# Edge sums of a relation layer by chunks of 128 edges, with the gathered rows stationary and VectorE adding up

### What does this kernel compute?

```python
x = _layernorm(x + L0(...))
weight = einsum('rb,bio->rio', w_comp, bases)      # 32 relations, 8 bases of 512 x 512
h_rel  = einsum('ni,rio->rno', x, weight)
msg    = h_rel[etype, src] * norm
out    = segment_sum(msg, dst, num_segments=n_nodes) + h_bias
x = _layernorm(x + out)
```

### Which lines change?

Windows are given up. Every tile takes 20 slots of one chunk each. In a slot the gathered rows are stationary, in four pieces of 128 features, and the chunk's 128 coefficients (8 bases x 16 destinations, counted from the chunk's first destination) are the moving columns, so that the sum comes out with features on the partitions. VectorE adds the bank to YT at the chunk's position, which it reads from a table into a register. Five buffers hold gathered rows, four banks the slots' sums, three buffers YT; GpSimd zeroes YT. The 32 base products of a tile stand in one block behind the next tile's fifth slot (share is 32). Rarely used extra trips serve chunks that span more than 16 destinations or exceed 20 slots. The loops over tiles are unrolled; the table of windows goes, one of positions comes.

```diff
+    SL = -(-(-(-E // (P * NT)) + 2) // 4) * 4
+    RG = 5
...
+            def gather(T, j, first):
+                q, r = divmod(SL * T + j, RG)
+                if r == 0:
+                    pool.tensor_copy(idx[:, q % 2, :], ed[:, 0, ds(first + j, RG)]).then_inc(s["rg_idx"], 1)
+                    pool.wait_ge(s["rg_idx"], q + 1)
+                if q:
+                    pool.wait_ge(s["rg_ps"], SL * T + j - RG + 1)
...
+                pool.indirect_dma_start(G[:, r, :], None, x1_dram,
+                                        bass.IndirectOffsetOnAxis(ap=idx[:, q % 2, r:r + 1], axis=0)
+                                        ).then_inc(s["rg_in%d" % r], 16)
...
-            pe.wait_ge(s["base_in"], 16 * (BS + 1))
...
+            def slot(T, j):
+                q, r = divmod(SL * T + j, RG)
+                B, jj = divmod(SL * T + j, 4)
+                if jj == 0:
+                    pe.wait_ge(s["rg_coef"], B + 1)
+                pe.wait_ge(s["rg_in%d" % r], 16 * (q + 1))
+                if B:
+                    pe.wait_ge(s["rg_acc"], SL * T + j - 3)
                 for k in range(KC):
+                    last = mm(bank(jj)[:, k * P:(k + 1) * P], G[:, r, k * P:(k + 1) * P], CO[:, B % 2, jj, :])
+                last.then_inc(s["rg_ps"], 1)
...
+            def times_bases(T, lo, hi):
+                if lo == 0:
+                    pe.wait_ge(s["rg_acc"], SL * T + SL)
+                    if T == 0:
+                        pe.wait_ge(s["base_in"], 16 * BS)
+                    if T >= 2:
+                        pe.wait_ge(s["rel_read"], T - 1)
+                for n in range(lo, hi):
+                    b, k = divmod(n, KC)
+                    last = mm(bank(4 + T % 2)[0:TR, :], YT[T % 3][:, k * BS + b, 0:TR], bases[:, b, k, :],
+                              n == 0, n == BS * KC - 1)
...
+            share = BS * KC
+            for T in range(NT):
+                for j in range(SL):
+                    slot(T, j)
+                    if T and j >= 4 and (j - 4) * share < BS * KC:
+                        times_bases(T - 1, (j - 4) * share, min((j - 3) * share, BS * KC))
...
-            dve.wait_ge(s["base_in"], 16 * (BS + 1))
...
+            def coefficients(T, b, first):
+                B = SL // 4 * T + b
...
+                dve.tensor_tensor(OH, niota[:, :].unsqueeze(1).broadcast_to([P, 4, WD]),
+                                  nd[:, T % 2, ds(c, 4)].unsqueeze(2).broadcast_to([P, 4, WD]),
+                                  ALU.is_equal).then_inc(s["rg_oh"], 1)
+                dve.wait_ge(s["rg_oh"], B + 1)
+                dve.tensor_tensor(CO[:, B % 2].rearrange("p j (b n) -> p j b n", b=BS),
+                                  OH.unsqueeze(2).broadcast_to([P, 4, BS, WD]),
+                                  coef[:, ds(c, 4), :].unsqueeze(3).broadcast_to([P, 4, BS, WD]),
+                                  ALU.mult).then_inc(s["rg_coef"], 1)
...
+            def accumulate(T, j, first):
+                pos = dve.value_load(tabp[0:1, ds(CHP * T + j + first, 1)], min_val=0, max_val=TR)
+                to = YT[T % 3][:, :, ds(pos, WD)]
+                if j == 0:
+                    dve.wait_ge(s["yt_zero"], T + 1)
+                dve.wait_ge(s["rg_ps"], SL * T + j + 1)
+                if SL * T + j:
+                    dve.wait_ge(s["rg_acc"], SL * T + j)
+                dve.tensor_tensor(to, to, bank(j % 4).rearrange("p (r n) -> p r n", n=WD), ALU.add
+                                  ).then_inc(s["rg_acc"], 1)
...
+            for T in range(NT):
+                for b in range(SL // 4):
+                    if b < SL // 4 - 1:
+                        coefficients(T, b + 1, first)
+                    for j in range(4 * b, 4 * b + 4):
+                        accumulate(T, j, first)
+                    if b == 1 and T >= 2:
+                        finish(T - 2)
...
+            finish(NT - 2)
             finish(NT - 1)
```

### What does the profiler show before the change?

How to read it: one execution, slowest core, us unless ns; L and a number is a source line. 1 busy time by engine, 2 the same in 40 slices (tenths; PEclk the granted TensorE clock), 3 DMA queues, 4 the chain that set the end, 5 groups by cost and what they waited for, 6 DMA issues and landing times. The chain is left out here.

```text
span 2720.7 us, 38738 instructions
## 1 busy us (share of the span) xinstructions
PE 2431.9 (89%) x12160; PEld 1757.5 (65%) x12161; DVE 1122.2 (41%) x2458; ACT 799.8 (29%) x1415; POOL 489.2 (18%) x583
## 2 busy tenths in 40 slices
PE   1778599999989999989999998999997799999998
PEld 0677388886568887658888666888854344444443
DVE  7778734334543333554333454333354111121111
ACT  0111244442234444114444212444411111121111
POOL 4556550000000000000000000000000634445441
PEclk9988699999999999999999999999999899999999
DMA  1211010011000003000001200000241633444431
GB/s 21 83 28 29 3 15 12 12 53 57 23 25 12 8 4 105 12 28 13 12 12 35 72 20 27 12 4 12 94 131 38 190 101 102 129 123 128 116 107 42
DMA packets 88460, 139.36 MB, mean 51 GB/s; under 512 B 21104, under 2 KB 46601, under 8 KB 88182
## 3 DMA queue, kind: packets, MB, share of 16 engines
q0 software_dynamic: 25376, 66.25, 9.1%
q1 hardware_dynamic: 62965, 71.68, 9.0%
HBM read 122.12 MB, written 18.08 MB: 52 GB/s over the span
## 5 line engine op out<-in xcount | busy, mean ns | idle before, releaser
L769 PE MATMUL ps<-hbuf 128*125 128x125 bf16 (+2 forms) x4100 | 753.6, 342 | 97.7 <-DVE hbuf L1416 42.8
L769 PEld LDWEIGHTS ps<-hbuf 128*125 128x125 bf16 (+2 forms) x4100 | 527.3, 176 | 233.7 <-issue 129.0
L1331 DVE CUSTOM_DVE_ANT_0 hbuf<-ps,arena 125x1250 f32<-125x1250 f32 x160 | 233.4, 1459 | 334.7 <-PE ps L769 334.7
L569 POOL CAST idx<-ed 128x4 int32 x80 | 17.1, 214 | 1891.2 <-issue 1724.1
L655 ACT ACTIVATE hbuf<-hbuf,small 125x1250 f32<-125x1250 f32 x160 | 214.2, 1339 | 340.9 <-DVE small L1336 340.9
L769 PE MATMUL ps<-arena 128*125 128x512 f32 x640 | 277.3, 594 | 9.0 <-ACT arena L739 9.0
L558 POOL DMA_INDIRECT hbuf<-x_dram,idx x250 | 247.9, 992 | 117.6 <-POOL idx L569 62.0
L769 PE MATMUL ps<-y_hi,w_hi 128*128 128x500 f32 (+1 forms) x576 | 214.2, 372 | 13.2 <-DVE y_lo L1260 11.0
L769 PEld LDWEIGHTS ps<-arena 128*125 128x125 f32 x640 | 119.4, 188 | 161.0 <-issue 149.6
L667 ACT ACTIVATE hbuf<-ps 125x1250 f32<-125x1250 f32 x160 | 194.6, 1216 | 45.2 <-PE ps L934 44.4
L769 PE MATMUL ps<-y_hi,w_lo 128*128 128x500 f32 (+1 forms) x576 | 206.1, 358 | 0.0
(11 more groups left out here) (177 smaller groups left out, 2745.5 us busy)
## 6 DMA issues: line engine op xcount, KB each, us to landing
xs<-x_dram SPq DMA_DIRECT2D x4, 2500.0 KB
x_dram<-xs SPq DMA_DIRECT2D x40, 250.0 KB
w<-in_L_gnn_m_w SPq DMA_DIRECT2D x8, 1024.0 KB
arena<-in_L_gnn_bases SPq DMA_DIRECT2D x8, 1024.0 KB
hbuf<-in_L_gnn_wq SPq DMA_DIRECT2D x16, 256.0 KB
hbuf<-in_L_gnn_wk SPq DMA_DIRECT2D x16, 256.0 KB
hbuf<-in_L_gnn_wv SPq DMA_DIRECT2D x16, 256.0 KB
w<-in_L_gnn_wo SPq DMA_DIRECT2D x4, 1024.0 KB
```

Of the source, the lines that this page charges most:

```text
L569: pool.tensor_copy(idx[:, st, :], ed[:, 0, ds(first, RU)]).then_inc(s["rg_idx"], 1)
L769: return pe.matmul(o_, l_, r_, start=start, stop=stop)
L1331: dve.tensor_tensor_reduce(out=S[0:TR, t % 2], in0=ps_s[0:TR, 0:N], in1=Lb[:, t, :], scale=1.0, scalar=-3.0e38, op0=ALU.add, op1=ALU.max, ...
```

### What were the times without the change?

| what | value |
|---|---|
| median of 3 runs | 2717.94 us (2717.93 to 2720.56) |
| the profiled execution | span 2720.7 us (the slowest of the three runs took 2720.56 us) |
| TensorE busy over the span | 2431.9 us (89%) |
| VectorE, ScalarE, GpSimd busy | 1122.2, 799.8, 489.2 us |
| relation layer, about 2130 us to the end | 591 us |

### What was predicted before the run?

TensorE was taken to bound the relation layer before the change, VectorE and GpSimd the edge slots after it. Savings of 40 us over ten tiles, 10 at the layer's start and 3 in setup gave 2718 - 53 = 2665 us, range 2618 to 2712.

### What happened to the run time?

Run time went up by 0.67%.

The changed kernel is slower by 0.7%: 2737.25 us (2734.94 to 2739.68) against 2717.93 us, a ratio of 1.0067 (95% interval 1.0053 to 1.0081). The profiled execution took 2736.95 us, with a span of 2735.1 us. The prediction was 2665 us, faster.

A forecast was written before the change was run, and what follows sets the result against it.

The forecast's parts named there:

- The tile comes to 28.6 + 25.7 = 54.3 us.: Relation layer: one tile's base products at 28.6 us plus its edge slots at 25.7 us, from 59 us before.
- The 25.7 us for edges: Relation layer: a tile's 20 slots paced by VectorE and GpSimd, not TensorE, about 25 to 26 us.
- 1.15 was taken: VectorE in the relation layer: add, quarter of the coefficients and semaphores, estimated at 1.15 us a slot.
- about 1.3 was taken: GpSimd in the relation layer: one gather a slot, 0.99 us, about 1.3 us with its gaps.
- the prediction took 40: Relation layer: the saving over ten tiles, taken as 40 us.
- 37 to 48 us less: Relation layer: the range of the saving over ten tiles, of which 40 us was taken.
- 244 products: Relation layer before the change: edge products of 512 columns, counted within a tile's other 30.5 us.
- VectorE's backlog: Relation layer: part of it and five gathers hidden behind the base products, giving about 25 to 26 us a tile.
- The 10 us at the start of the layer: Ahead of the first edge product: VectorE and TensorE no longer wait for the last bases, 10 us less.
- The 3 us for a shorter table setup: Start of the kernel: a shorter table setup saves perhaps 3 us.
- 125 ns was taken: TensorE edge products: eight records a slot at 125 ns each, 1.0 us a slot.
- The rival feared most: Relation layer: slot chain unhidden at 1.8 us, tile 28.6 + 36 us, about 2760 us; chance of slower 0.11.

### Why was the prediction wrong?

**The main cause.** At each tile's end the changed kernel empties its own pipeline: GpSimd waits for the tile's last slot before it gathers for the next tile, and VectorE makes the next tile's first coefficients only after its last add and 2.2 to 2.6 us of register loads and branches. TensorE idles 5.6 to 6.3 us at each of nine boundaries, 52 us. With both engines running on over the boundary (and the extra trips, none of which these edges take, left out) the kernel took 2683.66 us instead of 2737.25 us, 1.3% less than before the change; from the first edge product to the end it was 567.1 us instead of 613.7, and 599.0 before the change. With GpSimd alone running on it was 612.1 us, with VectorE and TensorE alone 617.9 us: the gap at a boundary is then still 5.3 and 5.7 us on average instead of 5.8, so the two chains end within about half a microsecond of each other, and either one alone holds the boundary.

**The step that failed: "The tile comes to 28.6 + 25.7 = 54.3 us."** The 28.6 us are the 32 base products with their idle time. The 25.7 us for edges added up rates per slot and took the slots of one tile to follow those of the other without a break. Edges measured 33.0 us a tile, 7.3 us more. Without the drain, with both engines running on, they measured 27.6 us (a tile of 55.1 us less the block of 27.5), so 5.4 of the 7.3 us are the boundary, a term that the sum put at nothing, and 1.9 us are left. The wait on GpSimd stands in the changed code, ahead of trips that never run with these edges.

The rates per slot were close. On VectorE adds follow one another at 0.92 us and the coefficients of four slots put in 0.99 us (adds at 2326.10 and 2328.01 us with them between), which gives an estimate of 1.17 us a slot, where 1.15 was taken. On GpSimd gathers follow one another at 1.25 us, but with the copy of the indices ahead of every fifth one, which the sum has no term for, five take 7.36 us (2314.94 to 2322.30 us): 1.47 us each, where about 1.3 was taken. Over the fifteen slots of a tile that are not ready behind the block this is an estimate of 2.6 us, enough for the 1.9 us. Without the drain the layer was 31.9 us shorter than before the change (599.0 less 567.1), where the prediction took 40. Two readings in its text don't follow from its rows: 591 us over ten tiles less 54.3 us a tile gives 48 us, and no sum gives the lower end of "37 to 48 us less"; and its 244 products are those of all ten tiles, not of one.

**A second part was mis-sized.** Part of VectorE's backlog was counted as hidden behind the block of base products. But the layer norm of an earlier tile was placed behind the adds of slots 4 to 7, just after the block, where VectorE is needed; TensorE waited 1.8 to 2.6 us for it. With the norm one group of slots earlier the kernel took 2722.80 us, with the boundaries as they were; the two mends together were not run.

**The 10 us at the start of the layer did not come.** They were taken off because VectorE no longer waits for the last bases. TensorE's wait ahead of the first edge product did fall, from 22.24 to 18.67 us, but no further, because it passed from the coefficients to the gathered rows: the coefficients were made at 2118.95 us and the first product began at 2121.37 us. The 3.6 us don't show in the time, since the network ahead ended 3.2 us later in this profile (2102.70 us, before 2099.52 us), and the first product had begun at 2121.75 us before the change. The 3 us for a shorter table setup came at first: the first one-hot of the counting stage started at 70.77 us instead of 76.07 us. These 5 us were gone again by the layer, in code that was not touched; what took them stays open, and the start of the layer spread over 7.7 us among profiles of kernels alike up to there.

**What was right.** Base products stayed at 27.5 us a tile. Transposes and ScalarE's copies left the path. Edge records cost 116 ns in a burst (4.63 us for 40), where 125 ns was taken. The rival feared most, a chain of 1.8 us a slot because of a register load ahead of every add (about 2760 us), hardly shows: in a run of adds they follow one another at 0.92 us, 0.69 us of them work. So the slower side was reached by another way than the one named, and at 2737 us.

**The clock.** TensorE's granted clock in the layer was 0.88 to 0.91 in most windows of 100 us, before 0.97 to 1.00. Windows of 4 us around one boundary (busy time and instructions of PE, PEld, DVE, ACT and POOL; then granted clock, DMA share, GB/s):

```profile
2332.00:2336.00 4.00, 1.39 (x11) 1.01 (x9) 2.46 (x4) 0.00 (x0) 0.44 (x2) 1.00 0.02 4
2336.00:2340.00 4.00, 0.54 (x2) 0.57 (x3) 1.65 (x5) 0.00 (x0) 3.09 (x4) 0.62 0.47 130
2340.00:2344.00 4.00, 4.00 (x22) 4.00 (x21) 1.97 (x3) 0.00 (x0) 3.69 (x3) 0.53 0.69 200
2344.00:2348.00 4.00, 4.00 (x25) 2.98 (x25) 2.86 (x6) 0.00 (x0) 3.19 (x3) 1.00 0.02 4
```

Behind the idle gap the clock is at its lower level, 1.2 GHz, for most of five slots, which take 6.97 us on average against 4.63 us at 2.4 GHz. The Trainium skill's page "TensorE: Matmul & The Clock Gate" says, in its part on the clock gate, that an idle array is set back to half clock and has to be released by activity; the trace agrees, with 0.62 and 0.53 behind 5.79 us of idle time. Without the drain the same five slots, waiting for rows, still took 6.1 us at one boundary (2312.94 to 2319.06 us), 0.9 us less. Over the layer the edge products' busy time fell from 235.5 to 223.0 us without the drain, and the idle time ahead of them from 114.1 to 80.4 us: of the 46.6 us gained some 12 came with shorter products and some 34 with less waiting. No run separates the two, since the clock fell where the gaps stood.

### What carries over to other kernels?

When work is cut into slots, price the boundary of the outer loop too: go through every engine's code between the last slot of one tile and the first of the next, and look for waits on "all of the tile", for register loads and for the first operands of the next tile made late. Two chains that end together hide each other: within the layer removing one gave 1.6 us and removing the other nothing, removing both 46.6 us, so a single-change experiment that shows no gain doesn't clear its suspect. Code for cases that never occur still costs its waits and branches, here 2.2 to 2.6 us on VectorE at each boundary.

### What did the runs show of the hardware?

To skip two conditional loops, with four register loads, VectorE took 2.23 to 2.60 us between its last add and its next operation at the nine boundaries, while a register load ahead of an add within a run of adds left only 0.23 us between them.

With VectorE alone running on over the boundary, so that its coefficients were ready and the rows came last, a gather of 128 rows of 2 KB begun at 2332.94 us let the first product start at 2336.38 us: 3.4 us from issue to use, and 3.4 to 3.6 us at eight of the nine boundaries, 4.3 us at one. A pipeline that starts gathering only at the boundary pays this there. The Trainium skill's page "DMA: Bandwidth & Descriptors", in "Anatomy of one DMA — SWDGE (gpsimd) path", gives 2.0 us and the bytes over 436 GB/s, an estimate of 2.6 us for 256 KB. The measured time, which runs from the start of the gather instruction to the product, is longer and decides here.
